# A third outer-spectrum buffer, two loads issued by ScalarE, and a new order of work in a conv / spectral-mixing / FFN kernel

## What was changed

ScalarE's queue now issues two loads that SyncE issued: `h` (1176 KB) at the start of a turn, and `x_sb` (1176 KB) ahead of its first HT instead of right after the last store of t1. `outer` has three buffers for two; to make room `h_norm` has three for four, `y16` one for two, and a constant matrix is built in the space of `hn` (not shown). The tables of the order are new throughout; ring numbers and semaphore counts follow.

```diff
@@ -92,21 +92,21 @@
 
 
 STAGES = {
-    1: {"M1": (0.0, 11.9, NC), "M2": (5.0, 11.5, NC), "T": (14.0, 11.8, NC), "W1": (23.0, 11.5, NC),
-        "A": (32.5, 11.9, NC)},
-    2: {"B": (0.5, 4.3, KINDS * NG), "W": (16.5, 9.7, ND), "IB": (28.0, 8.9, ND)},
-    3: {"AP": (-5.0, 11.5, NC), "S2": (8.0, 10.6, NC), "N2": (17.0, 11.0, NC), "T2": (17.5, 11.0, NC),
-        "F1": (18.5, 11.7, NC), "G": (20.5, 10.3, NC), "F2": (33.5, 11.4, NC)},
-    "next": {"L0S": (35.5, 6.2, NC), "L0N": (127.5, 2.9, NC), "HT": (102.0, 2.1, NC)},
-    "fetch": {"FETCH": (-18.5, 10.5, NC - 3)},
-    "fetch next": {"FETCH NEXT": (95.0, 3.8, 3)},
+    1: {"M1": (-1.0, 11.7, NC), "M2": (8.0, 11.3, NC), "T": (11.5, 12.4, NC), "W1": (20.5, 11.9, NC),
+        "A": (23.0, 12.2, NC)},
+    2: {"B": (12.5, 3.8, KINDS * NG), "W": (27.0, 8.7, ND), "IB": (30.0, 8.5, ND)},
+    3: {"AP": (-6.0, 11.1, NC), "S2": (1.0, 10.7, NC), "N2": (12.5, 10.8, NC), "T2": (13.0, 10.2, NC),
+        "F1": (17.0, 11.5, NC), "G": (12.5, 10.7, NC), "F2": (33.5, 11.4, NC)},
+    "next": {"L0S": (37.5, 6.9, NC), "L0N": (142.0, 5.8, NC), "HT": (100.5, 1.6, NC)},
+    "fetch": {"FETCH": (4.5, 11.7, NC - 3)},
+    "fetch next": {"FETCH NEXT": (81.0, 5.2, 3)},
 }
 
 LATER = {
-    "act": {"F2": 1.5, "T2": 0.5, "B": 1.5, "IB": 1.0, "HT": 7.0, "A": 1.0, "S2": 1.5, "W": 1.0, "F1": 1.0, "M1": 1.0, "N2": -2.0},
-    "dve": {"B": 1.5, "M2": 1.0, "T": -0.5, "F2": 3.5, "S2": 3.0, "L0N": -17.5, "G": 8.0, "N2": -11.0, "L0S": -6.0, "AP": 0.5},
-    "pool": {"B": 4.5, "T": 0.5, "S2": 6.5, "L0N": -49.0, "L0S": -4.0},
-    "sp": {"M2": 20.5, "IB": 12.0, "A": 15.0, "FETCH": -12.0, "FETCH NEXT": 3.0},
+    "act": {"F2": 1.0, "T2": 0.5, "B": 2.0, "IB": 1.5, "HT": 39.5, "A": 1.0, "S2": 0.5, "F1": 1.5, "M1": 0.5, "N2": -5.0},
+    "dve": {"B": 4.0, "M2": 0.5, "T": 1.5, "F2": 4.0, "S2": 2.5, "L0N": -32.5, "G": 12.5, "N2": -18.0, "L0S": -9.5, "W1": 0.5, "AP": 1.5},
+    "pool": {"B": 6.0, "T": 6.0, "S2": 5.0, "L0N": -58.5, "L0S": -0.5},
+    "sp": {"M2": 29.0, "IB": 18.5, "A": 28.5, "FETCH": -41.5, "FETCH NEXT": 4.5},
     "pe": {},
...
-        h_norm = sb("h_norm", [PT, 4, CH, C])
+        h_norm = sb("h_norm", [PT, 3, CH, C])
-        outer = sb("outer", [ROWS, 2, CH, H2])
+        outer = sb("outer", [ROWS, 3, CH, H2])
-        y16 = sb("y16", [C, 2, CW], F16)
+        y16 = sb("y16", [C, CW], F16)
-        outer_stored = [signal(f"outer_stored{n}", 4 - n, 32) for n in range(2)]
+        outer_stored = [signal(f"outer_stored{n}", len(range(n, NC, 3)), 32) for n in range(3)]
...
-                followed = kind in ("start", "first", "second", "steady")
-
-                def load_x():
-                    sp.dma_start(x_sb[0:C, :], x_img[bass.ds(n + 1, 1), :, :].rearrange("o c t -> (o c) t")
...
-                if followed:
-
-                    sp.wait_ge(h_normed.sem, h_normed.at(n))
-                    sp.dma_start(h[:, :, :, :].rearrange("p k q c -> p k (q c)"),
-                                 h_dram[:, :, bass.ds((n + 1) * (NQ * CC), NQ * CC)].rearrange("k p f -> p k f")
-                                 ).then_inc(h_loaded.sem, 16)
-                if kind == "start":
-                    load_x()
...
-                        if followed and c == NC - 1:
-                            load_x()
...
-                        b, j = before(n + 1, c, NC, 4)
+                        b, j = before(n + 1, c, NC, 3)
                         pool.wait_ge(ht_made.sem, ht_made.at(b, j))
...
+                def load_x():
+                    act.dma_start(x_sb[:, :], x_img[bass.ds(n + 1, 1), :, :].rearrange("o c t -> (o c) t")
+                                  ).then_inc(x_loaded.sem, 16)
+
+                if kind in ("start", "first", "second", "steady"):
+
+                    act.wait_ge(h_normed.sem, h_normed.at(n))
+                    act.dma_start(h[:, :, :, :].rearrange("p k q c -> p k (q c)"),
+                                  h_dram[:, :, bass.ds((n + 1) * (NQ * CC), NQ * CC)].rearrange("k p f -> p k f")
+                                  ).then_inc(h_loaded.sem, 16)
...
                     if name == "HT":
+                        if c == 0:
+
+                            if kind != "start":
+                                act.wait_ge(t1_done.sem, t1_done.at(n))
+                            load_x()
                         act.wait_ge(ht_made.sem, ht_made.at(n + 1, c))
...
-                        b, j = before(n, c, NC, 2)
-
-                        act.wait_ge(outer_stored[c % 2].sem, outer_stored[c % 2].at(b, j // 2))
+                        b, j = before(n, c, NC, 3)
+
+                        act.wait_ge(outer_stored[c % 3].sem, outer_stored[c % 3].at(b, j // 3))
                         for m in range(2):
...
-                        act.wait_ge(result_done.sem, result_done.at(*before(n, c, NC, 2)))
-                        nc.scalar.copy(y16[:, c % 2, :], bank("F2", c, 0, CW, C)).then_inc(y16_done.sem, 1)
+                        act.wait_ge(result_done.sem, result_done.at(*before(n, c, NC, 1)))
+                        nc.scalar.copy(y16[:, :], bank("F2", c, 0, CW, C)).then_inc(y16_done.sem, 1)
```

More of the change, by code:

```diff
@@ L607, in turns @@
             turn("end", NB + 1)
-        constant_rows(nc, wts, inner, back, act1, psum)
+        constant_rows(nc, wts, inner, back, act1, hn[:, 0:C], psum)
         credit_all(nc, signals)
@@ L616, in turn @@
                 p1, p2, p3 = (kind in k for k in (PART1, PART2, PART3))
-                followed = kind in ("start", "first", "second", "steady")
-                def load_x():
-                    sp.dma_start(x_sb[0:C, :], x_img[bass.ds(n + 1, 1), :, :].rearrange("o c t -> (o c) t")
-                                 ).then_inc(x_loaded.sem, 16)
                 def fetch_t1(turn_, c):
@@ L660, in turn @@
                         for rows in (slice(0, PT), slice(PT, ROWS)):
-                            sp.dma_start(g_dram[CH * c:CH * c + CH, rows, :].rearrange("q m h -> m q h"), outer[rows, c % 2, :, :]
-                                         ).then_inc(outer_stored[c % 2].sem, 16)
+                            sp.dma_start(g_dram[CH * c:CH * c + CH, rows, :].rearrange("q m h -> m q h"), outer[rows, c % 3, :, :]
+                                         ).then_inc(outer_stored[c % 3].sem, 16)
                     if name == "A" and c == NC - 1:
@@ L724, in turn @@
                             last = nc.gpsimd.tensor_scalar(
-                                h_norm[:, c % 4, j, :].rearrange("p (k c) -> p k c", c=CC), h[:, :, q, :],
+                                h_norm[:, c % 3, j, :].rearrange("p (k c) -> p k c", c=CC), h[:, :, q, :],
                                 sums[0][:, q, 3:4], scales[0][:, q:q + 1], ALU.add, ALU.mult)
@@ L791, in turn @@
                     if name == "A":
-                        b, j = before(n, c, NC, 2)
-                        act.wait_ge(outer_stored[c % 2].sem, outer_stored[c % 2].at(b, j // 2))
+                        b, j = before(n, c, NC, 3)
+                        act.wait_ge(outer_stored[c % 3].sem, outer_stored[c % 3].at(b, j // 3))
                         for m in range(2):
                             act.wait_ge(outer_made.sem, outer_made.at(n, 2 * c + m))
-                            nc.scalar.copy(outer[:, c % 2, 2 * m:2 * m + 2, :].rearrange("p t h -> p (t h)"),
+                            nc.scalar.copy(outer[:, c % 3, 2 * m:2 * m + 2, :].rearrange("p t h -> p (t h)"),
                                            bank("A", c, m, 2 * H2, ROWS)).then_inc(outer_done.sem, 1)
@@ L966, in turn @@
                         dve.wait_ge(y16_done.sem, y16_done.at(n, c))
-                        v = y16[:, c % 2, :]
+                        v = y16[:, :]
                         nc.vector.tensor_scalar(v, v, fb2_q[:, 0:1], None, ALU.add).then_inc(yb_done.sem, 1)
@@ L1005, in turn @@
                             at = CH - 1 - (CH // 2 * (j % 2) + j // 2)
-                            last = pe.transpose(dst[:, at * PT:(at + 1) * PT], h_norm[:, c % 4, j, :],
+                            last = pe.transpose(dst[:, at * PT:(at + 1) * PT], h_norm[:, c % 3, j, :],
                                                 ident[0:PT, 0:PT])
@@ L1113, in _, with constant_rows @@
             turns(pe, turn)
-def constant_rows(nc, wts, inner, back, act1, psum):
+def constant_rows(nc, wts, inner, back, act1, centre, psum):
     with (nc.Block() as block, nc.semaphore("rows_moved") as rows_moved, nc.semaphore("rows_set") as rows_set,
@@ L1138, in _ @@
         def _(dve):
+            nc.vector.tensor_scalar(centre, wts.ident[0:C, 0:C], 1.0 / C, None, ALU.subtract).then_inc(centred, 1)
             nc.vector.memset(constant, 0.0).then_inc(rows_set, 1)
@@ L1141, in _ @@
             nc.vector.memset(constant.rearrange("o (q m) -> o q m", m=ROWS)[:, :, 0:1], PT / NTOK ** 0.5).then_inc(rows_set, 1)
-            dve.wait_ge(centred, 1)
+            dve.wait_ge(centred, 2)
             nc.vector.tensor_copy(wts.aw1[:, :], psum[0:C, 0, 0:H2])
```

(7 more changed lines are left out.)

## The program it belongs to

```python
# layer 0, channels last: 7x7 depthwise convolution, layer norm, MLP, residual
h = conv7x7_depthwise(x) + conv_b
h = layernorm(h) * ln_g + ln_b                     # over the 96 channels
x = x + layer_scale * (gelu(h @ w1 + b1) @ w2 + b2)      # hidden width 384
# layer 1 on t = 3136 tokens of 96 channels
u = relu(bn1(layernorm(t) @ aw1.T))                # width 192
X = fft(u, axis=tokens, norm='ortho')
xr = relu(X.real * rd - X.imag * id + rb); xi = relu(X.imag * rd + X.real * id + ib)
t = t + bn2(ifft(xr + 1j * xi).real @ aw2.T)
t = t + ffn_fp8(layernorm(t))                      # 96 -> 384 -> 96, fp8 products, fp16 sums
```

## Baseline

| What | Before |
|---|---|
| Median of 3 runs | 4539.91 us |
| Profiled execution: its time, its span | 4545.77 us, 4544.0 us |
| Busy: PE, DVE, ACT, POOL (share of span) | 88%, 63%, 54%, 39% |
| One turn, 2000 to 2119 us: PE, DVE, ACT, POOL busy | 107.65, 83.23, 69.80, 51.27 us |
| The same turn: granted clock, DMA share | 0.91, 0.42 |
| 2008 to 2016 us: PE busy, granted clock | 7.89 of 8.00 us, 1.00 |
| 2040 to 2048 us: PE busy, granted clock | 8.00 of 8.00 us, 0.79 |
| 2048 to 2056 us: PE busy, granted clock | 7.35 of 8.00 us, 1.00 |
| POOL h_norm, L724 (L0N): one of four per chunk | 534 ns |
| ACT outer, L797, waiting for DMA outer_spectrum, 2000 to 2500 us | 20.8 us in 5 waits, longest 4.7 us |
| SyncE's queue waiting at L679 (IB) / L684, 860 to 4330 us | 1178.5 us in 176 / 174.2 us in 29 |

### One profiled run, no edit

One profiled execution on the slowest core, in us unless ns is written; L12 is line 12 of the kernel. 1 busy time (PEld: TensorE's weight loads), 2 busy tenths in 40 slices (PEclk: granted clock), 3 DMA queues, 4 the chain that ended last, 5 costly groups with the idle time before them and its releaser, 6 DMA issues.

```text
span 4544.0 us, 82774 instructions
## 1 busy us (share of the span) xinstructions
PE 3990.9 (88%) x21010; PEld 2872.4 (63%) x21010; DVE 2879.7 (63%) x9311; ACT 2468.6 (54%) x5250; POOL 1768.9 (39%) x2437
## 2 busy tenths in 40 slices
PE   5999959888988898999999999999988989899975
PEld 2444436666666666666676667666666666666663
DVE  2333335566766677667777777767766777676764
ACT  2433424455555555556566556655555655565554
POOL 1111163444444444444444444444444444444421
PEclk9999979999999999999999999999999999999986
DMA  6666533444444444434444444444444444444331
GB/s 155 166 174 173 163 96 89 113 116 118 119 110 118 119 118 119 118 109 104 110 110 112 110 116 112 114 111 119 118 116 116 119 113 119 116 118 117 109 92 50
DMA packets 402457, 535.30 MB, mean 118 GB/s; under 512 B 218665, under 2 KB 378905, under 8 KB 382873
## 3 DMA queue, kind: packets, MB, share of 16 engines
q1 hardware_dynamic: 387964, 513.26, 41.7%
q10 hardware_dynamic: 14272, 20.04, 1.8%
HBM read 296.68 MB, written 236.50 MB: 117 GB/s over the span
## 4 chain that ended last, share of the span: by engine, by line
PE 53%; DMA 15%; DVE 4%; issue 4%; ACT 3%; SPq 3%; POOL 3%; POOLq 0%; DVEq 0%; ACTq 0%
PE psum L1019 10%; PE psum L1013 7%; PE psum L1053 6%; DMA outer_spectrum<-outer 5%; PE psum L1033 5%; PE psum L1041 5%; DMA inner_inverse<-unmixed 4%; DMA inner<-outer_spectrum 4%; PE psum L1082 3%; PE psum L1064 3%; PE psum L1075 3%; PE psum L1103 3%; PE psum L1110 2%; ACT xn L829 2%; POOL scales L707 2%
## 5 line engine op out<-in xcount | busy, mean ns | idle before, releaser
L707 POOL TENSOR_TENSOR scales<-sums,minus_half 112x4 f32<-112x4 f32 (+1 forms) x480 | 658.4, 1372 | 1010.7 <-DVE sums L874 1010.7
L753 POOL TENSOR_TENSOR both<-plus,minus 128x224 f32<-128x224 f32 (+2 forms) x768 | 487.9, 656 | 1140.4 <-DVE minus L932 915.7
L1013 PE MATMUL psum<-hn,w_sb 96*128 96x448 f32 x1344 | 594.3, 582 | 1.6 <-ACT hn L774 1.6
L1019 PE MATMUL psum<-hid,w_sb 128*96 128x448 f32 x1344 | 577.7, 568 | 9.0 <-ACT hid L789 8.9
L789 ACT ACTIVATE hid<-psum,b_sb 128x448 f32<-128x448 f32 x672 | 416.4, 631 | 304.8 <-PE psum L1013 271.9
L932 DVE SCALAR_TENSOR_TENSOR plus<-psum,spec,uw 128x224 f32<-128x224 f32 (+2 forms) x768 | 325.0, 423 | 310.4 <-ACT uw L807 307.4
L401 PE MATMUL c_psum<-c_xt,c_toeplitz 128*112 128x448 f32 x1152 | 476.3, 551 | 48.3 <-ACT c_xt L343 24.4
L724 POOL TENSOR_SCALAR h_norm<-h,sums,scales 112x96 f32<-112x96 f32 x896 | 463.6, 534 | 69.7 <-PE psum L1006 69.4
L807 ACT ACTIVATE uw<-psum,spec 128x224 f32<-128x224 f32 (+2 forms) x768 | 361.2, 525 | 237.8 <-PE psum L1053 237.8
L1053 PE MATMUL psum<-inner_dft,inner 112*128 112x112 f32 x2816 | 419.9, 298 | 74.5 <-DMA inner<-outer_spectrum 74.5
L1053 PEld LDWEIGHTS psum<-inner_dft,inner 112*128 112x128 f32 x2816 | 396.4, 213 | 131.4 <-issue 113.6
(11 more groups left out here) (97 smaller groups left out, 7245.8 us busy)
## 6 DMA issues: line engine op xcount, KB each, us to landing
outer_spectrum<-outer SPq DMA_DIRECT2D x224, 336.0 KB
inner<-outer_spectrum SPq DMA_DIRECT2D x32, 1764.0 KB, 11.3
c_xpad<-x SPq DMA_DIRECT2D x96, 392.0 KB, 11.3
h_tokens<-c_h SPq DMA_DIRECT2D x24, 1568.0 KB, 8.3
h<-h_tokens SPq DMA_DIRECT2D x32, 1176.0 KB, 17.9
x_sb<-x SPq DMA_DIRECT2D x32, 1176.0 KB, 7.6
residual_stream<-t SPq DMA_DIRECT2D x224, 168.0 KB, 2.5
inner_inverse<-unmixed SPq DMA_DIRECT2D x224, 168.0 KB, 2.3
```

Source lines behind the costliest of these rows:

```text
L707: nc.gpsimd.tensor_tensor(scales[which][:, at:at + w], su[:, :, 5], minus_half[:, 0:w], ALU.pow).then_inc(ready.sem, 1)
L753: last = nc.gpsimd.tensor_tensor(both[:, g % 2, kind, 0:w, k * PT // 2:(k + 1) * PT // 2], half(plus), half(minus), ALU.subtract if k else ...
L1013: pe.matmul(bank("M1", c, m, CW, 128), w1_sb[:, m * 128:(m + 1) * 128], hn[:, c * CW:(c + 1) * CW], start=True, stop=True).then_inc(m1_mad ...
L1019: last = pe.matmul(dst, w2_sb[:, m, :], hid[:, c % 2, m, :], start=(m == 0), stop=(m == KF - 1))
```

## Measured

The kernel now needs 3.9% less time.

| | Before | After |
|---|---|---|
| Median | 4542.61 us (4 runs, 4538.33 to 4553.29) | 4367.47 us (4 runs, 4362.75 to 4370.28) |
| Ratio | | 0.961, 95% interval 0.959 to 0.963 |
| Profiled execution, span | 4544.0 us | 4361.0 us |
| Mean granted clock | 0.921 | 0.944 |
| One turn, from the first matmul of B to the next turn's | 118.8 us (2036.6 to 2155.4) | 112.9 us (1984.5 to 2097.4) |

The account below looks back on a forecast made before the run. TensorE was taken to bound the image phase, busy 107.65 of a turn's 119 us. Less idling (9.8 to about 6 us) and slow-clock loss (6.6 to about 4) save 6.4 us over 30 turns: 4540 - 190 = 4350 us, range 4220 to 4500.

Parts of the forecast that it names:

- the boundary costs 16.4 us a turn, in three waits and a slow clock: Turn boundary: TensorE's waits for back, hn and inner cost 9.8 us, the slow clock 6.6; some 490 us over 30 turns.
- about 6 us of idling and 4 us of slow clock stay, with one gap instead of three: Turn boundary after the change: idling falls from 9.8 to about 6 us, slow-clock loss from 6.6 to about 4.
- the third outer buffer ends the wait for hn, 3.9 us a turn: ScalarE sits behind a full pair of outer buffers while TensorE waits for hn; a third should end that, 3.9 us.
- the x load leaves the place before the last inner_inverse store, so back comes earlier: That store took 6.64 us behind the x load, median landing 2.3; the back load can start some 3 us earlier.
- the late B hides the wait for inner in the changed kernel: B moves from place 0.5 to 12.5, behind some 8 us of other work, hiding the inner wait of 2.2 us.
- this competition: The x and h loads on a second queue compete with the outer store and the inner load; no size given.
- the ring of three h_norm buffers leaves 5 to 6 us of idling ahead of AP: After the first HT: four normalisation chunks, 8.5 us of GpSimd against about 3 of TensorE, leave 5 to 6 us idling.
- the sum of 190 us: Whole forecast gain: 6.4 us a turn from less idling and a shorter slow-clock stretch, times 30 turns.

## Looking back

### Why the prediction was right in its number, and not in all its steps

It said 4350 us, 4220 to 4500; measured were 4367.47 us. That the number came so close is partly luck, as the steps show.

Three waits of TensorE at the boundary of a turn are judged below: for `back` (the load of the transposed inner inverse), for `hn` (which ScalarE writes from the transposes HT, and which the next transposes and the first matmuls of a turn wait for) and for `inner` (the load of the spectrum that `outer_spectrum` takes through DRAM).

**The main cause is the order of work.** The new tables of the order alone, with all loads on SyncE and the old buffers, brought the kernel from 4541.42 to 4338.04 us; the whole change without them took 4693.78 us, slower than before. The tables start B, the first user of the spectrum that is stored and loaded again at the end of each turn, at place 12.5 instead of 0.5, so that TensorE has other work while the two transfers run, and set the rest of the turn to suit. With the tables alone the 64.4 us of waiting for that load are gone, the wait for hn falls from 104.0 to 16.4 us, and TensorE is busy 104.8 us less for the same matmuls: its gaps lie together, and busy time times the missing clock is 3.2 us a turn for 6.3. The row that moves B (with W and IB) gives 68 us alone, and with the new tables but that row as before the kernel took 4789.64 us. How the rest of the 203 us is shared among the other rows and offsets is open. The prediction's sum put only the 2.2 us a turn of the inner wait, some 66 us, down to the order.

**Step: the boundary costs 16.4 us a turn, in three waits and a slow clock.** Right as the place of the gain: the turn went from 118.8 to 112.9 us. TensorE's listed waits fell from 308.0 to 216.2 us, 3.2 us a turn in 29 turns, where 3.8 were forecast.

**Step: about 6 us of idling and 4 us of slow clock stay, with one gap instead of three.** The sizes are near, the reason is not. The idling left is some 4 us a turn ahead of AP, the first stage that needs `back` (5 to 6 forecast) and 2.3 at B (none forecast): the two errors cancel. By the rows of one boundary the slow clock costs 3.9 us for 6.6; over all turns it is 4.6 for 6.3. But there are two slow stretches in a turn and not one: the wait for inner comes when the clock is back at 1.00, and eight matmuls behind it take 1.66 us for 1.04. With the loads of h and x put back on SyncE's queue the idling does lie together, and the clock costs 3.4 us a turn.

**Step: the third outer buffer ends the wait for hn, 3.9 us a turn.** Wrong in its cause. With the new order and two outer buffers that wait was already down to 16.4 us in all, and ScalarE, which stood 107.2 us at a full pair of outer buffers before, did not wait for one at all. (The third buffer alone, in the old order, was not run.) In the new order with all loads on SyncE, the buffer part of the change (three outer, three h_norm, one y16) made 4338.04 into 4329.31 us, with intervals of the ratios that overlap. In the old order with ScalarE's loads the same part made 4629.00 into 4693.78 us, slower.

**Step: the x load leaves the place before the last inner_inverse store, so back comes earlier.** Right: the wait for back, 105.9 us before, is gone from TensorE's waits, and the back load is issued 1.6 us behind that store instead of 6.7. By these distances the load starts some 5 us earlier, where 3 were forecast.

**Step: the late B hides the wait for inner in the changed kernel.** This is the step that failed. The order does hide it, but only with the loads of h and x on SyncE's queue at their old places. In the changed kernel it was 65.3 us, as much as before: the x load on ScalarE's queue runs beside the outer store, which took 12.18 us in place of 7.08, and the h load, issued at 2083.62 us in the same boundary, beside the end of that store and the inner load, 9.47 us in place of 5.40. The prediction named this competition and gave it no price. The price is 38 us: with the two loads put back on SyncE's queue the kernel took 4329.31 us and TensorE did not wait for inner. It is not paid in longer waits, which are 7.2 and 7.0 us a turn, but in the clock: TensorE is busy 3898.7 us for 3930.9 with the same matmuls. In the old order, with little work ahead of B, the same move cost 88 us. Queue and place of the loads were moved together in these runs, so which of the two makes them collide with the store is open. The Trainium skill ("DMA: Bandwidth & Descriptors", section Issuing engines are not separate DMA queues) says that transfers of all issuing engines end on the same 16 DMA engines and interleave. The traces agree: the urgent store is 5.1 us longer when the second queue has a load in flight beside it.

**Step: the ring of three h_norm buffers leaves 5 to 6 us of idling ahead of AP.** GpSimd's h_norm is the wait, but the step is too large: 98.2 us in 29 turns are 3.4 us a turn, some 4 with what is left of the wait for hn. The sixteen normalisations behind the first HT were priced at 0.534 us, a mean over the kernel; at the boundary at 2075 us they took 7.05 us together, 0.44 each, for 8.5 forecast. Nor is most of the wait the ring's: with four h_norm buffers in the new order it is 78.0 us, with three and all loads on SyncE 112.8, so the ring adds some 1.2 us a turn. That was offset by a shorter wait for back (102.6 to 63.9 us), which follows behind it.

So the misses pulled in opposite directions, and that the sum of 190 us met the measured 175 is luck in part: the order alone brought 203 us, where the sum put some 66 down to it; the third buffer, with 3.9 us a turn in the sum, brought nothing that the runs show; and moving the loads took 38 us that had no term.

### What to carry to other kernels

Where a transfer round trip sits at the seam of a software pipeline, first move its consumer behind independent work; but look over the offsets of all engines with it: here a single row moved alone gave a third of the gain, and put back alone made the kernel slower than before. Count the gaps of TensorE as well as their length: two gaps with full speed between them cost two slow stretches. Moving a load with slack to a second issuing queue freed one small store here (the wait for back) and stretched another transfer that was in flight at its new moment (the outer store): place such a load where no urgent transfer is in flight, and price both sides. Before crediting a buffer with a wait, ask whether the wait's release would have been early enough in the new order without it.

### What the runs showed of the hardware

The last outer stores of a turn took 7.08 us in the chain of before, 12.18 us in that of the changed kernel and 13.67 us with the loads of h and x alone moved to ScalarE's queue, for the same bytes; the medians over all boundaries are 7.16, 11.75 and 14.12 us. A store of 42 KB issued behind the load of x on the same queue took 6.6 us to land, and 1.5 us where that load was not ahead of it. A wait of 2.74 us for inner was enough to be followed by matmuls at the slow level (1.66 us for eight that take 1.04 us at full clock), so a short gap costs TensorE more than its length. Two kernels with nearly the same waits (208.2 and 204.8 us) differ by 34.7 us in span, 32.2 of them in TensorE's busy time for the same matmuls.
